# The mixture's router: order of the shared expert's work, group choice by maxima, and the first gathers

**Profiler page.** One profiled execution on the slowest core, in us unless ns is written; L12 is line 12 of the kernel. 1 busy time (PEld: TensorE's weight loads), 2 busy tenths in 40 slices (PEclk: granted clock), 3 DMA queues, 4 the chain that ended last, 5 costly groups with the idle time before them and its releaser, 6 DMA issues. The chain is left out here.

```text
span 1905.1 us, 35512 instructions
## 1 busy us (share of the span) xinstructions
PE 1626.7 (85%) x11276; PEld 1238.0 (65%) x11277; DVE 1141.6 (60%) x3215; ACT 892.0 (47%) x2105; POOL 930.1 (49%) x973
## 2 busy tenths in 40 slices
PE   5799778899999999957149966999999899999985
PEld 3577435577677777634037744788888778788874
DVE  4688498333333333364768856677777767777752
ACT  2677421233333333314036644566666656666651
POOL 3333323577677777646011126655555555555430
PEclk9899898899999999979569987899999999999998
DMA  2344320376665548353020011000002020000001
GB/s 78 124 150 144 130 68 1 110 249 209 203 217 177 174 147 256 127 217 142 0 94 2 2 32 71 1 1 1 2 1 89 17 81 1 1 1 1 2 1 44
DMA packets 84961, 160.45 MB, mean 84 GB/s; under 512 B 19372, under 2 KB 61408, under 8 KB 81760
## 3 DMA queue, kind: packets, MB, share of 16 engines
q1 hardware_dynamic: 66016, 103.69, 16.8%
q0 software_dynamic: 18816, 55.07, 8.8%
HBM read 115.81 MB, written 42.81 MB: 83 GB/s over the span
## 5 line engine op out<-in xcount | busy, mean ns | idle before, releaser
L1853 PE MATMUL ex_psG<-dp_wgu,ex_xT 128*128 x672 | 244.3, 486 | 0.6 <-SPq L1783 0.5
L1896 DVE TENSOR_TENSOR ex_hd<-ex_sg,ex_psG 128x176 f32<-128x176 f32 x168 | 56.7, 338 | 280.3 <-ACT ex_sg L1883 280.3
L2261 POOL TENSOR_TENSOR tl_ta<-tl_ta,tl_tb 128x512 f32<-128x512 f32 x64 | 84.5, 1323 | 286.8 <-DVE tl_tb L2613 286.8
L1826 POOL DMA_INDIRECT moe_outs<-ex_yo,ex_idxs x168 | 165.9, 988 | 89.3 <-issue 53.1
L1820 POOL DMA_INDIRECT ex_xg<-moe_rows,ex_idxb x168 | 163.2, 971 | 52.1 <-issue 44.2
L1859 PE MATMUL ex_psD<-dp_wd,ex_hT 128*128 x672 | 172.6, 379 | 0.6 <-ACT ex_hT L1878 0.6
L1859 PEld LDWEIGHTS ex_psD<-dp_wd,ex_hT 128*128 128x128 f32 x672 | 127.6, 190 | 44.8 <-issue 0.8
L1853 PEld LDWEIGHTS ex_psG<-dp_wgu,ex_xT 128*128 128x128 f32 x672 | 114.5, 190 | 64.4 <-issue 14.7
L2501 ACT ACTIVATE tf_pm<-tf_pm,tl_nb,tl_rqk 128x256 f32<-128x256 f32 x256 | 151.0, 594 | 9.7 <-DVE tl_nb L2644 9.1
L1873 ACT ACTIVATE ex_xT<-ex_psX 128x256 f32<-128x256 f32 x168 | 64.4, 383 | 137.8 <-PE ex_psX L1840 137.0
L1883 ACT ACTIVATE ex_sg<-ex_psG 128x176 f32<-128x176 f32 x168 | 53.3, 317 | 160.8 <-PE ex_psG L1853 160.8
(11 more groups left out here) (411 smaller groups left out, 4449.7 us busy)
## 6 DMA issues: line engine op xcount, KB each, us to landing
dp_wgu<-L_ffn_guT SPq DMA_DIRECT2D x64, 352.0 KB
tu_rows<-moe_outs SPq DMA_DIRECT2D x16, 1024.0 KB
dp_wd<-L_ffn_dT SPq DMA_DIRECT2D x64, 176.0 KB
ad_raw<-tf_split SPq DMA_DIRECT2D x16, 426.5 KB
tfw_hi<-ad_high SPq DMA_DIRECT2D x16, 426.5 KB, 4.9
tfw_lo<-ad_low SPq DMA_DIRECT2D x16, 426.5 KB, 3.0
ea_wqkv_hi<-tfw_hi SPq DMA_DIRECT2D x2, 1536.0 KB, 6.1
ea_wqkv_lo<-tfw_lo SPq DMA_DIRECT2D x2, 1536.0 KB, 9.3
```

What stands on the lines that cost most here:

```text
L1826: pool.indirect_dma_start(out=dp.outs, out_offset=bass.IndirectOffsetOnAxis(ap=idxs[:, u.s:u.s + 1], axis=0), in_=yo[:, u.s, :], in_offset ...
L1853: mm = pe.matmul(psG[:, a.par, 0:2 * EI], xT[:, a.par, k, :], wgu[:, bass.ds(expert_a % RING, 1), k, :], start=(k == 0), stop=(k == KC - 1))
```

**Timings so far.**

| what | value |
|---|---|
| median of 3 runs | 1898.63 us (1898.11 to 1903.68) |
| the profiled execution | 1906.83 us, span 1905.1 us |
| busy over the span | PE 85%, DVE 60%, ACT 47%, POOL 49% |
| router, 215 to 342 us; first expert transpose | 347.59 us |
| 240.0 to 288.2 us (48.2) | PE 32.9, DVE 46.3, ACT 10.9, POOL 13.1 us busy, granted clock 0.90 |
| 288.2 to 341.7 us (53.5) | PE 48.0, DVE 44.1, ACT 10.1, POOL 19.0 us busy, granted clock 0.93 |
| one gather issue on POOL (L1820) | 971 ns mean |

**Reference program.**

```python
logits = x @ gate_w.T
scores = jax.nn.sigmoid(logits)
scores_for_choice = scores + gate_bias[None, :]
grp = scores_for_choice.reshape(T, NG, E // NG)
group_scores = jnp.sum(jax.lax.top_k(grp, 2)[0], axis=-1)
_, gidx = jax.lax.top_k(group_scores, TOPK_GROUP)
gmask = jnp.zeros((T, NG)).at[jnp.arange(T)[:, None], gidx].set(1.0)
emask = jnp.repeat(gmask, E // NG, axis=1)
masked = jnp.where(emask > 0, scores_for_choice, 0.0)
_, topk_idx = jax.lax.top_k(masked, TOP_K)
topk_w = jnp.take_along_axis(scores, topk_idx, axis=1)
topk_w = topk_w / (jnp.sum(topk_w, axis=-1, keepdims=True) + 1e-20) * ROUTED_SCALE
rw = jnp.zeros((T, E)).at[jnp.arange(T)[:, None], topk_idx].add(topk_w)
_mlp = lambda x, gw, uw, dw: _silu(x @ gw.T) * (x @ uw.T) @ dw.T
expert_out = jax.vmap(lambda gw_, uw_, dw_: _mlp(x, gw_, uw_, dw_))(Wg, Wu, Wd)
out = jnp.einsum('eth,te->th', expert_out, rw) + _mlp(x, Sg, Su, Sd)
```

**Modification.** The group choice takes each tile's sorted maxima of the eight group scores, overwrites the last four, and marks the remaining four in `gs` by a replacement. Four matmuls of the shared expert's first piece go between the logits of the blocks. After the counts come pair 1, block 2's three pieces and pairs 2 and 3; block 3's three pieces and two pairs follow every second one-hot product, and the last two pairs come after the loop, added to `keep.x` by VectorE. The scaling of `ohp` by the token number moves from VectorE to ScalarE. The table of places is made after the fifth tile of the loop. The first weights are loaded before the router's tables are stored, and the first six gathers are issued in the router.

```diff
+        self.idxb = c.sb("idxb", [P, STEPS], I32)
+        self.xg = c.sb("xg", [P, STEPS, ROW])
+        self.s_g = [c.sem(f"g{s}") for s in range(STEPS)]
...
+            sp.wait_ge(s_wz, 1)
+            for s in range(RING):
+                sp.dma_start(dp.wgu[:, s], A[pre + "guT"][s].rearrange("(k p) n -> p k n", p=P)).then_inc(s_ring, 16)
+                sp.dma_start(dp.wd[0:EH, s], A[pre + "dT"][s].rearrange("(k p) n -> p k n", p=EH)).then_inc(s_ring, 16)
...
+            pool.wait_ge(s_out, 16 * (3 + NB))
+            pool.wait_ge(s_ix, 1)
+            for g in range(LEAD):
+                pool.nop(nofuse=True)
+                pool.indirect_dma_start(
+                    out=dp.xg[:, g, :], out_offset=None, in_=dp.rows,
+                    in_offset=bass.IndirectOffsetOnAxis(ap=dp.idxb[:, g:g + 1], axis=0)).then_inc(dp.s_g[g], 16)
 
...
+            def up_piece(half, k):
+                ps, c0 = (psG, psU)[half], half * SI
+                return pe.matmul(ps[:], sguT[:, k, c0:c0 + P], xnT[:, k, 0:W], start=(k == 0), stop=(k == KC - 1))
...
+                if blk == 0:
+                    pe.wait_ge(s_wg, 16)
+                    up_piece(0, 0)
+                elif blk == 1:
+                    up_piece(0, 1).then_inc(s_g, 1)
+                elif blk == 2:
+                    up_piece(1, 0)
+                    up_piece(1, 1).then_inc(s_u, 1)
+            pe.wait_ge(s_ws, 48)
...
+                pairs = ((psG[:], s_g, s_si), (psU[:], s_u, s_su))
+                if u == 1:
+                    pe.wait_ge(s_xt, NB)
+                    pairs = ((psT[:, 0], s_g, s_si), (psT[:, 1], s_u, s_su))
+                for half, (ps, s_done, s_read) in enumerate(pairs):
+                    wait(pe, s_read, u - 1 if u <= 2 else u)
...
-                pe.wait_ge(s_oh, 2 * n + 2)
+                pe.wait_ge(s_oh, n + 1)
+                pe.wait_ge(s_ot, n + 1)
...
+            up(0, 1)
+            up(0, 2)
             for f in range(len(SCH)):
                 up(1, f)
...
+            down_pair(0)
...
+            down_pair(1)
+            for f in range(len(SCH)):
+                up(2, f)
+            down_pair(2)
+            down_pair(3)
+            work = [(up, (3, f)) for f in range(len(SCH))] + [(down_pair, (4,)), (down_pair, (5,))]
             for n in range(NT):
-                if n < len(work):
-                    part, which = work[n]
+                tokens(n, n % OHS)
+                if n % 2 == 1 and n // 2 < len(work):
+                    part, which = work[n // 2]
                     part(*which)
-                tokens(n, n % OHS)
...
+            down_pair(6)
+            down_pair(7)
...
+            def numbered(n):
+                act.wait_ge(s_op, n + 1)
+                act.activation(ohp[:, n % OHS], ohp[:, n % OHS], ACT.Identity, scale=token[:, n:n + 1]).then_inc(s_ot, 1)
...
+            work = [(gated, (3, f)) for f in range(len(SCH))] + [(output, (4,)), (output, (5,))]
+            numbered(0)
+            numbered(1)
+            for n in range(2, NT, 2):
+                numbered(n)
+                numbered(n + 1)
+                if n // 2 - 1 < len(work):
+                    part, which = work[n // 2 - 1]
+                    part(*which)
...
-            dve.tensor_tensor(cmp[:], other, me, ALU.is_equal).then_inc(s_v, 1)
-            v.next()
-            dve.tensor_tensor(cmp2[:], other, me, ALU.is_gt).then_inc(s_v, 1)
+            for n in range(NT):
+                dve.max(gtop[:, n, :], gs[:, n, :]).then_inc(s_v, 1)
+                v.next()
+            dve.wait_ge(s_v, v.n)
+            dve.memset(gtop[:, :, TOPG:GROUPS], FAR).then_inc(s_v, 1)
...
+            for n in range(NT):
+                dve.match_replace(gs[:, n, :], gtop[:, n, :], gs[:, n, :], FAR).then_inc(s_v, 1)
+                v.next()
+            dve.wait_ge(s_v, v.n)
+
+            dve.scalar_tensor_tensor(sfc[:].rearrange("p n (g j) -> p (n g) j", g=GROUPS),
+                                     gs[:].rearrange("p n g -> p (n g)")[:, :, None].to_broadcast([P, NT * GROUPS, GE]),
+                                     0.5 * FAR, sfc[:].rearrange("p n (g j) -> p (n g) j", g=GROUPS),
+                                     ALU.is_lt, ALU.mult).then_inc(s_v, 1)
...
-            flat = place[:].rearrange("p n e -> p (n e)")
-            dve.tensor_tensor_scan(flat, unit[:], sel[:].rearrange("p n e -> p (n e)"), 0.0, ALU.mult,
-                                   ALU.add).then_inc(s_place, 1)
-            dve.wait_ge(s_place, 1)
-            dve.tensor_scalar(flat, flat, pbase[:, 0:1], None, ALU.add).then_inc(s_place, 1)
...
             for n in range(NT):
                 s = n % OHS
                 wait(dve, s_tok, n - OHS + 1)
-                compare(ohp[:, s], n, 0, P).then_inc(s_v, 1)
+                compare(ohp[:, s], n, 0, P).then_inc(s_op, 1)
                 compare(ohg[:, s], n, TOPK, GMAX).then_inc(s_oh, 1)
-                dve.wait_ge(s_v, v.next())
-                dve.tensor_scalar(ohp[:, s], ohp[:, s], token[:, n:n + 1], None, ALU.mult).then_inc(s_oh, 1)
-
-
-            dve.wait_ge(s_er, 1)
-            dve.tensor_copy(dp.eid[:, 2:], psU[0:1, 0:2 * P]).then_inc(s_cp, 1)
+                if n == 4:
+                    places()
+
...
+            dve.tensor_copy(dp.idxb[:], dp.idx[:, 0:STEPS]).then_inc(s_ix, 1)
+            dve.wait_ge(s_er, 1)
+            dve.tensor_copy(dp.eid[:, 2:], psU[0:1, 0:2 * P])
+            for j in range(6, 2 * NB):
+                output(j)
...
+                if t.live and not (isinstance(t.i, int) and t.g < LEAD):
```

More of the change, by code:

```diff
@@ L1174 @@
 STEPS = 8
+LEAD = 6
 ROW = D + 2 * E
@@ L1239, in router @@
         gs = c.sb("gs", [P, NT, GROUPS])
[L1240 to L1243, removed]
+        gtop = c.sb("gtop", [P, NT, GROUPS])
         top = c.sb("top", [P, NT, TOPK])
@@ L1286, in router @@
         s_wb = c.sem("wb")
+        s_wg = c.sem("wg")
         s_ws = c.sem("ws")
@@ L1308, in router @@
         s_cp = c.sem("cp")
+        s_op = c.sem("op")
         s_oh = c.sem("oh")
+        s_ot = c.sem("ot")
+        s_ix = c.sem("ix")
         s_tok = c.sem("tok")
@@ L1326, in _ @@
             sp.dma_start(gbias[:], row(A[pre + "gate_bias"]).to_broadcast([P, E])).then_inc(s_wb, 16)
-            sp.dma_start(sguT[:], A[pre + "SguT"].rearrange("(k p) n -> p k n", p=P)).then_inc(s_ws, 16)
+            sp.dma_start(sguT[:], A[pre + "SguT"].rearrange("(k p) n -> p k n", p=P)).then_inc(s_wg, 16)
             for f, n in enumerate(SCH):
@@ L1339, in _ @@
             sp.dma_start(dp.rows[0:T, D + E:ROW].rearrange("(t p) c -> p t c", p=P), place[:]).then_inc(s_out, 16)
[L1340 to L1343, removed]
             sp.wait_ge(s_out, 16 * (3 + NB))
@@ L1356, in _ @@
             pool.memset(ones[:], 1.0).then_inc(s_c, 1)
-            pool.memset(before[:].rearrange("p g h -> p (g h)"), 1.0).then_inc(s_c, 1)
             pool.iota(iog[:], pattern=[[1, GMAX]], base=0, channel_multiplier=0,
@@ L1372, in _ @@
             pool.memset(dp.wd[:].rearrange("p r k n -> p (r k n)"), 0.0).then_inc(s_wz, 1)
-            pool.wait_ge(s_c, 12)
+            pool.wait_ge(s_c, 11)
             pool.affine_select(out=tri[:], in_=tri[:], compare_op=ALU.is_ge, fill=0.0, base=-1,
                                pattern=[[1, P]], channel_multiplier=-1).then_inc(s_c, 1)
-            pool.affine_select(out=before[:], in_=before[:], compare_op=ALU.is_ge, fill=0.0, base=-1,
-                               pattern=[[1, GROUPS], [-1, GROUPS]], channel_multiplier=0).then_inc(s_c, 1)
             def add(j):
@@ L1395, in _ @@
                     add(2 * blk - 1)
-            add(2 * NB - 2)
-            add(2 * NB - 1)
+            pool.wait_ge(s_out, 16 * (3 + NB))
[5 more added lines that the diff above has]
+                    in_offset=bass.IndirectOffsetOnAxis(ap=dp.idxb[:, g:g + 1], axis=0)).then_inc(dp.s_g[g], 16)
         @block.tensor
@@ L1426, in _ @@
                 mm.then_inc(s_bt, 1)
-            pe.wait_ge(s_ws, 64)
+                if blk == 0:
[7 more added lines that the diff above has]
+            pe.wait_ge(s_ws, 48)
             def down_pair(j):
@@ L1446, in up @@
                 n, u = SCH[f], blk * len(SCH) + f
-                for half, (ps, s_done, s_read) in enumerate(((psG, s_g, s_si), (psU, s_u, s_su))):
-                    wait(pe, s_read, u)
+                pairs = ((psG[:], s_g, s_si), (psU[:], s_u, s_su))
[4 more added lines that the diff above has]
+                    wait(pe, s_read, u - 1 if u <= 2 else u)
                     c0 = half * SI + f * P
@@ L1462, in tokens @@
                 mm.then_inc(s_tok, 1)
-            for f in range(len(SCH)):
-                up(0, f)
+            up(0, 1)
+            up(0, 2)
             for f in range(len(SCH)):
                 up(1, f)
-            down(0)
-            pe.wait_ge(s_c, 14)
+            down_pair(0)
+            pe.wait_ge(s_c, 12)
             pe.wait_ge(s_sel, 1)
             pe.wait_ge(s_sc, NB)
```

(85 more changed lines are left out.)

**After the run.** The kernel now needs 0.68% less time.

| what | before | changed |
|---|---|---|
| median, same chip and session (4 runs each) | 1901.16 us (1898.11 to 1904.70) | 1888.28 us (1887.45 to 1889.38) |
| ratio, 95% interval | | 0.9932 (0.9916 to 0.9947) |
| span of the profiled execution | 1905.1 us | 1885.9 us |

The account below looks back on a forecast made before the run. TensorE paced the one-hot loop; VectorE would become its bound. Products end 23 us earlier, the handover gives back 2.6, leaving 20 us off 1898.63: 1879 us predicted, range 1870 to 1888.

Parts of the forecast that it names:

- the handover: Between last one-hot product and first expert transpose: 7.9 us becomes perhaps 10.5 with six gathers, last pairs and barrier, giving back 2.6.
- the bound: In the one-hot loop: VectorE becomes the bound, 34 us in all against 51.5, with TensorE left some 26 us.
- The start of the loop: Ahead of the first one-hot comparison: group choice and moved places save time, scores come later; loop starts about 7 us earlier.
- the delayed scores: In the router ahead of the loop: shared-expert pieces put between the logits delay the scores by an estimated 2 us.
- The feared case: At the router's end: GpSimd's wait for the place table's store, six gathers and last pairs cost over 20 us: 1900 us.

**Why the forecast had the direction right and the size wrong.**

**The main cause.** The kernel got faster because pieces of the shared expert's matmuls, those of one block of tokens, left the loop of the one-hot products, which TensorE paced, for a stretch ahead of it in which TensorE had stood idle (15.3 us there before, 2.1 after). The loop fell from 51.5 to 34.3 us. With that block alone put back between the products, the loop took 49.3 us and the kernel 1901.15 us, 1.0012 of the kernel before (0.9999 to 1.0025), where the changed kernel stands at 0.9932; the first expert transpose came 13.9 us later, of the 14.5 us that the change had gained there. The block put back held one piece, 3.6 us of TensorE, that had run ahead of the loop in the kernel before, so by estimate the order accounts for 10.3 to 13.9 of the 14.5 us. The last two pairs of the shared expert left the loop too, to stand behind it; no run put them back, and they belong to the handover below. The parts do not add up: with the scaling of one table alone put back on VectorE, the first transpose came 6.5 us later, because VectorE sets the pace once TensorE is relieved. The Trainium skill (Perfetto Trace Analysis, section Optimization Strategies under Optimizing DMA Performance) names the goal behind such a move: to keep the matmul engine as highly utilized as the program's semantics allow. The trace agrees ahead of the loop, where its busy share rose from 68% to 95% (32.83 of 48.12 us, 40.54 of 42.65).

**The loop: the bound right, the number partly by luck.** The forecast said that VectorE would become the bound and need 34 us. It took 34.3, without one wait, and six comparisons were slow, as forecast. Two errors cancelled: the table of places took 3.0 us in the loop (291.35 to 294.34) for the 4.1 counted, and the 1.3 us from VectorE's last comparison to the end of the last product (315.97 to 317.25) had not been counted. TensorE's own work there was 29.7 us for the 26 forecast, still below the bound. With the scaling of the table put back on VectorE, the loop took 40.6 us, 6.2 more, in line with sixteen times the 0.40 us that the scaling had cost; had TensorE still been the bound, it would have been hidden.

**The start of the loop: 3 us too early.** The forecast took 4 to 5 us from the group choice, 4.1 from the places and added 2 for the delayed scores: 7 us. The group choice gave even 5.5 (9.2 to 3.7), the places moved as said, the scores came 1.5 later. But the loop began only 4.0 us earlier. The step that failed is that the rest of VectorE's chain was taken to keep its durations: from the scores to the group sums it took 8.9 us for 6.9, and behind the choice another 2.1 us more came on. The moved shared work puts GpSimd's operations beside other instructions of the chain than before. Two such places in the changed kernel's timelines, of VectorE and then of GpSimd:

```profile
260.88 2.17 DVE L1652 TENSOR_TENSOR ro_rw<-ro_score,ro_sel 128x1024 f32<-128x1024 f32 x1
...
281.06 1.29 DVE L1705 TENSOR_SCALAR ro_sg_<-ro_si 128x128 int32<-128x128 int32 x1
```

```profile
260.51 1.46 POOL L1385 TENSOR_TENSOR keep_x_sb<-keep_x_sb,ro_shd 128x512 f32<-128x512 f32 x1 [1.36 <-ACT ro_shd L1550]
...
280.92 1.35 POOL L1385 TENSOR_TENSOR keep_x_sb<-keep_x_sb,ro_shd 128x512 f32<-128x512 f32 x1 [1.33 <-ACT ro_shd L1550]
```

The same VectorE instructions took 1.23 and 0.22 us in the kernel before, where GpSimd was not busy when they started. Outside the group choice and the places, five instructions of the chain were lengthened so in the changed kernel, by 0.97, 1.10, 0.86, 0.94 and 1.07 us, and one before, by 0.95: 4.0 us more, which is what was missed. With the block put back between the products, the second of the two instructions above took 0.22 us again and the loop began 67.7 us from the router's start for 68.8; the other four stayed long. That these four come from the pieces put between the logits was not tested.

**The handover: the term that was mis-sized.** From the last product to the first expert transpose it had taken 7.9 us. The forecast allowed 10.5, counting six gathers at 1.2 us, the last pairs and the barrier; it took 14.5. The gathers' issue, 7.5 us on GpSimd (319.15 to 326.67), was sized right. What stands around it got 3.3 us in the forecast and took 7.0: 1.9 from the last product to the first issue, 3.2 from the last issue to the barrier and 1.9 from there to the transpose. The issue outlasted VectorE's last sum at 325.1, and the barrier was passed 3.2 us after the last issue, where it had followed the router's last instruction by 0.9. With two early gathers instead of six, and nothing else changed, the barrier came 0.95 us after VectorE's last sum, the handover took 10.7 us, and the kernel 1884.79 us. With none the first transpose came 0.6 us earlier than with six, and the kernel took 1889.15 us (1888.28 with six): the wait for the gathers only moved from behind the barrier to ahead of it. How much of the 3.2 us is the last gather's transfer and how much the barrier itself was not separated by a run. The trace suggests the transfer: the six gathers took 3.0 us each from the start of their issue to landing (median), which puts the last one's landing near 328.7 and the barrier 1.2 us behind it. With two early gathers the floor is the last two pairs, whose last sum ends 7.9 us after the last product; another place for them was not tried.

**The sum.** Forecast: 23 us less to the last product, 2.6 given back, 20 left. The forecast's own terms give more than its 23: 7 at the loop's start and 17.5 in the loop (51.5 to 34) are 24.5, and 281 plus 34 is 315, not the 317 that it wrote. Measured in the traces: 4.0 at the loop's start and 17.1 in the loop, 21.1 in all; 6.6 given back; 14.5 left at the first expert tile. So two terms failed, 3 us at the start of the loop and 4 us in the handover; that the 23 came so near the 21.1 is in part the slip in its favour. The timed gain, 12.9 us, has an interval of about 10 to 16 us (0.9947 and 0.9916 of 1901), which holds the 14.5. The profiled spans alone, 19.2 us apart, would have seemed to confirm the forecast; 4.6 of it lie in an unchanged stage behind the experts and 1.3 ahead of the router.

**The feared case did not come.** GpSimd's wait for the store of the place table did not hold the gathers back: the first was issued 0.9 us after its indices were ready (318.24 to 319.15). The other half of that case, that six gathers hold back the router's end, did come, by 3.8 us against two gathers and not by the 20 that it needed.

**What to carry to other kernels.**

When an in-order engine idles ahead of a loop and paces it afterwards, its independent work can be moved across the boundary, as much as fits the idle time (here 15.3 us), and the loop gets shorter until another engine sets its pace (here VectorE, at 34 us). The moved work brings other engines' operations with it, and what they run beside changes too. Work issued early ahead of a barrier is hidden only as far as another engine keeps the barrier closed anyway: issue as many transfers as end by then (here two of six did; three to five were not tried) and leave the rest behind it. Count a changed stretch between two fixed marks of its own; the spans of two single executions carried 6 us of differences from stages that the change does not touch.

**What the runs showed of the hardware.**

- A VectorE instruction with two inputs in SBUF that started beside a running GpSimd operation took longer by what was left of that operation, less 0.1 to 0.2 us. The comparison into `ohg` at 285.00 took 2.03 us for 0.95 with 1.21 us left, the product into `rw` at 260.88 took 2.17 for 1.23 with 1.09 left, the group sums at 247.91 took 1.25 for 0.39 with 1.00 left. One with a single input was lengthened too (1.29 us for 0.22 at 281.06). The other way round, in the kernel before, GpSimd's addition that started at 264.33 beside a VectorE product took 2.23 us (1.26 for the same addition at 268.02 in the changed kernel), and the VectorE product kept its 1.23. The Trainium skill (SBUF — State Buffer, section Who interferes with whom) says that a VectorE instruction with two SBUF inputs contends with a GpSimd instruction that reads SBUF, that the shared pair of ports is an exclusive lock, and that the order of issue decides who blocks; the traces agree, with those numbers.
- TensorE's granted clock fell even after short idle times. In the changed kernel TensorE was idle for 0.87, 1.90 and 0.54 us ahead of and between its first products, and the stretch from 287 to 291 us shows a granted clock of 0.57, most of it at the lower level of 1.2 GHz; the products that start at 287.08 took 1.37 us for 0.82. Before, after 16.1 us of idling, it was 0.52 for the 6 us from 290. So closing the gap shortened the slow stretch and did not remove it.
- With the scaling put back on VectorE, TensorE waited 2.05 and 1.05 us near the loop's end, its clock was 0.55 from 319.5 to 331 us, and the first of the last two pairs took 4.80 us for 2.86. In the changed kernel, whose loop kept TensorE busier, that pair ran at full clock (1.00 from 317.7 to 320.6 us).
